# One-hot mixture of experts of layer 0: sorted token rows and indexed fetches in place of eight masked passes; and a later inversion in the small attentions

### Which function is being tuned?

```python
E, D, H = (8, 128, 512)
routing_logits = (x @ Wr + br) / TEMPERATURE
routing_probs = jax.nn.softmax(routing_logits, axis=-1)
indices = jnp.argmax(routing_probs, axis=-1)
out = jnp.zeros_like(x)
for i in range(num_experts):
    mask = (indices == i).astype(x.dtype)[..., None]
    xi = x * mask
    h = jax.nn.relu(xi @ W1[i] + b1[i])
    out = out + (h @ W2[i] + b2[i])
...
x = x + jnp.tanh(g_ffn[0]) * _L0_ffn_ref(_layernorm(x, axis=-1), ...)
```

### What does the change do?

Instead of eight masked passes over all tokens, `plan_sparse` computes the logits, the one-hot choice and, by products with a triangular and a constant matrix and a doubling sum over the 32 batches, each token's place in an order sorted by expert. Each expert's stretch is rounded up to whole tiles of 256 tokens, which makes 4096 / 256 + 7 = 23 tiles. The tokens are transposed to rows and written to DRAM by 32 indirect DMAs of GpSimd (128 rows of 512 bytes each). `experts_sparse` loads each tile's rows, fetches that tile's expert's weights by an indirect DMA (128 rows of 4,112 bytes, 526 KB), and computes both products with plain float32 matmuls; the hidden bias and rectifier are written as max(h + min(b, 0), -max(b, 0)), and the constants of the experts are added later. `collect_sparse` fetches the result rows by 32 more indirect DMAs, transposes them back and adds them to x. The DRAM copies that this needs (weights row by row, and zeros for the token rows) are made by DMAs queued in attention 0, and one small DMA in the plan block writes the biases. In `attention_small` the inversion of a group moves from batch step 4g+6 to 4g+8, the multiplication and addition from 4g+7 to 4g+9, and the last two groups are finished behind the loop.

```diff
-        return b // 4 - 1 if b % 4 == 3 and b >= 7 else None
+        return b // 4 - 2 if b % 4 == 1 and b >= 9 else None
@@ -1064,6 +1063,7 @@
                     multiply_values(b - 1, (2, 3))
                 if finished(b) is not None:
                     multiply_out(finished(b))
+            multiply_out(NG - 2)
-            normalise(NG - 1)
-            add_output(NG - 1)
+            for g in (NG - 2, NG - 1):
+                normalise(g)
+                add_output(g)
-                if b % 4 == 2 and b >= 6:
-                    invert(b // 4 - 1)
+                if b % 4 == 0 and b >= 8:
+                    invert(b // 4 - 2)
+            copy_output(NG - 2)
             invert(NG - 1)
             copy_output(NG - 1)
+TS = 256
+SH = TS // P
+
+
+def sparse_tiles(picks):
+
+    return (picks * T) // TS + E - 1
...
+def plan_sparse(nc, k, name, nt, loads):
...
+            pool.wait_ge(k.sp_zero_in, 16 * nt)
+            pool.wait_ge(places_ready, 1)
+            for b in range(B):
+                if b % TPG == 0:
+                    pool.wait_ge(stored_copy, b // TPG + 1)
+                pool.indirect_dma_start(k.sp_x_d[:, :], bass.IndirectOffsetOnAxis(k.sp_slot[:, b:b + 1], 0),
+                                        stage[b // TPG][:, b % TPG * P:(b % TPG + 1) * P], None).then_inc(scattered, 16)
+            pool.wait_ge(scattered, 16 * B)
+
+        @block.sync
+        def _(sp):
+            loads(sp)
+            for e in range(E):
+                dst = k.sp_w2[:, e * J * P:(e + 1) * J * P].rearrange("p (j c) -> p j c", j=J)
+                sp.dma_start(dst, by_chunk_rows(k.sp_w2_src[e])).then_inc(rows_out, 16)
+            sp.wait_ge(k.m0_in, k.m0_n)
+            sp.dma_start(k.sp_w_d[:, 2 * J * P:].rearrange("(e p) j -> p e j", e=E),
+                         k.b1_0[:, :].rearrange("p (e j) -> p e j", e=E)).then_inc(rows_out, 16)
+            sp.wait_ge(rows_out, 16 * (E + 1))
+            sp.wait_ge(k.sp_w_in, k.sp_w_n)
+
+        @block.tensor
+        def _(pe):
+            pe.wait_ge(k.m0_in, k.m0_n)
+            for b in range(B):
+                ins = pe.matmul(k.bank[0][:, b * E:(b + 1) * E], k.xn_t[:, b * P:(b + 1) * P], k.wr0[:, :], start=True, stop=True)
+            ins.then_inc(logits, 1)
+            pe.wait_ge(upper_ready, 2)
+            pe.matmul(k.bank[1][:, 0:P], k.mean[:, :], upper, start=True, stop=True).then_inc(iota_done, 1)
+            for g in range(G):
+                wait_past(pe, stored_copy, g - 3)
+                for i in range(TPG):
+                    at = g * GT + i * P
+                    ins = pe.transpose(k.bank[2 + g % 4][:, i * P:(i + 1) * P], k.xn_t[:, at:at + P], k.ident[:, :])
+                ins.then_inc(turned, 1)
+            pe.wait_ge(hot_ready, 1)
+            pe.matmul(k.bank[6][:, 0:B * E], upper, flat(hot), start=True, stop=True)
+            pe.matmul(k.bank[7][:, 0:B * E], k.mean[:, :], flat(hot), start=True, stop=True).then_inc(counted, 1)
...
+        @block.vector
...
+            step(dve.tensor_tensor(lb, la, each(k.iota[:, :], B), ALU.mult))
+            step(dve.tensor_reduce(s2, lb, AX.X, ALU.min))
+            dve.tensor_tensor(hot, each(k.iota[:, :], B), over(s2, E), ALU.is_equal).then_inc(hot_ready, 1)
+            dve.wait_ge(counted, 1)
+            step(dve.tensor_scalar(flat(tot), k.bank[7][:, 0:B * E], float(P), None, ALU.mult))
+            src, dst, d_ = tot, ca, 1
+            while d_ < B:
+                dve.tensor_copy(dst[:, 0:d_, :], src[:, 0:d_, :]).then_inc(small, 1)
+                n += 1
+                step(dve.tensor_tensor(dst[:, d_:, :], src[:, d_:, :], src[:, 0:B - d_, :], ALU.add))
+                src, dst, d_ = dst, (cb if dst is ca else ca), 2 * d_
+            cum = src
...
+            step(dve.tensor_tensor(owner, each(ends, nt), over(iota[:, 0:nt], E), ALU.is_le))
+            step(dve.tensor_reduce(ex, owner, AX.X, ALU.add))
+            step(dve.tensor_scalar(ex, ex, float(E - 1), float(P), ALU.min, ALU.mult))
+            step(dve.tensor_scalar(ex, ex, part, None, ALU.add))
+            step(dve.tensor_copy(k.sp_expert, ex))
+            step(dve.tensor_tensor(pos, three(k.bank[6][:, 0:B * E]), cum, ALU.add))
+            step(dve.tensor_tensor(pos, pos, tot, ALU.subtract))
+            step(dve.tensor_tensor(pos, pos, each(base, B), ALU.add))
+            step(dve.tensor_tensor(pos, pos, hot, ALU.mult))
+            step(dve.tensor_reduce(slot, pos, AX.X, ALU.add))
+            dve.tensor_copy(k.sp_slot, slot).then_inc(places_ready, 1)
+
+def experts_sparse(nc, k, name, nt):
...
+    NW, NX = 3, 3
...
+    with nc.Block() as block:
+        @block.gpsimd
+        def _(pool):
+            def fetch(t):
+                if t >= NW:
+                    pool.wait_ge(y_done, t - NW + 1)
+                    pool.wait_ge(bias_ready, 2 * (t - NW + 1))
+                pool.indirect_dma_start(wt[t % NW], None, k.sp_w_d[:, :],
+                                        bass.IndirectOffsetOnAxis(k.sp_expert[:, t:t + 1], 0)).then_inc(w_in[t % NW], 16)
+            for t in range(nt):
+                fetch(t)
+
+        @block.sync
+        def _(sp):
+            def rows_of(dram, t):
+                return dram[t * TS:(t + 1) * TS, :].rearrange("(s p) d -> p s d", s=SH)
+
+            def halves(tile):
+                return tile.rearrange("p (s d) -> p s d", s=SH)
+
+            def load(t):
+                if t >= NX:
+                    sp.wait_ge(tr_done, t - NX + 1)
+                sp.dma_start(halves(xs[t % NX]), rows_of(k.sp_x_d, t)).then_inc(x_in[t % NX], 16)
+
+            def save(t):
+                sp.wait_ge(y_ready, t + 1)
+                sp.dma_start(rows_of(k.sp_y_d, t), halves(ys[t % 2])).then_inc(y_out[t % 2], 16)
+            for t in range(nt):
+                load(t)
+                if t >= 2:
+                    save(t - 2)
+            save(nt - 2)
+            save(nt - 1)
+            for i in range(2):
+                sp.wait_ge(y_out[i], 16 * len(range(i, nt, 2)))
+
+        @block.tensor
+        def _(pe):
+            def turn(t):
+                pe.wait_ge(x_in[t % NX], 16 * (t // NX + 1))
+                if t >= 1:
+                    pe.wait_ge(x_ready, t)
+                for s in range(SH):
+                    ins = pe.transpose(X[:, s * P:(s + 1) * P], xs[t % NX][:, s * P:(s + 1) * P], k.ident[:, :])
+                ins.then_inc(tr_done, 1)
+
+            def first(t):
+                pe.wait_ge(w_in[t % NW], 16 * (t // NW + 1))
+                pe.wait_ge(x_ready, t + 1)
+                if t >= 1:
+                    pe.wait_ge(h_ready, J * t)
+                for j in range(J):
+                    pe.matmul(H[j][:, 0:TS], wt[t % NW][:, j * P:(j + 1) * P], xt[t % 2], start=True, stop=True).then_inc(h_done, 1)
+
+            def second(t):
+                if t >= 2:
+                    pe.wait_ge(y_ready, t - 1)
+                for j in range(J):
+                    pe.wait_ge(h_ready, J * t + j + 1)
+                for s in range(SH):
+                    for j in range(J):
+                        ins = pe.matmul(Y[t % 2][:, s * P:(s + 1) * P], ht[t % 2][:, j, s * P:(s + 1) * P],
+                                        wt[t % NW][:, (J + j) * P:(J + j + 1) * P], start=j == 0, stop=j == J - 1)
+                ins.then_inc(y_done, 1)
+
+            for e in range(E):
+                for j in range(J):
+                    at = (e * J + j) * P
+                    pe.matmul(C[:, 0:1], k.sp_w2[:, at:at + P], k.sp_relu_b[:, e * J + j:e * J + j + 1],
+                              start=e == 0 and j == 0, stop=False)
+            pe.matmul(C[:, 0:1], k.b2_8[:, :], k.ones8[:, :], start=False, stop=True).then_inc(c_done, 1)
+            turn(0)
+            for t in range(nt):
+                first(t)
+                if t + 1 < nt:
+                    turn(t + 1)
+                if t >= 1:
+                    second(t - 1)
+            second(nt - 1)
+
+        @block.vector
+        def _(dve):
+            def rectify(t):
+                w = wt[t % NW][:, 2 * J * P:]
+                if t >= 2:
+                    dve.wait_ge(h_ready, J * (t - 1))
+                dve.tensor_scalar(bias[t % 2][:, 0:J], w, 0.0, None, ALU.min).then_inc(bias_ready, 1)
+                dve.tensor_scalar(bias[t % 2][:, J:], w, -1.0, 0.0, ALU.mult, ALU.min).then_inc(bias_ready, 1)
+                dve.wait_ge(bias_ready, 2 * t + 2)
+                if t >= 2:
+                    dve.wait_ge(y_done, t - 1)
+                for j in range(J):
+                    dve.wait_ge(h_done, J * t + j + 1)
+                    dve.tensor_scalar(ht[t % 2][:, j, :], H[j][:, 0:TS], bias[t % 2][:, j:j + 1], bias[t % 2][:, J + j:J + j + 1],
+                                      ALU.add, ALU.max).then_inc(h_ready, 1)
+            dve.wait_ge(c_done, 1)
+            dve.tensor_scalar(k.sp_base, C[:, 0:1], k.gates[:, 4:5], None, ALU.mult).then_inc(c_ready, 1)
```

(216 more changed lines are left out.)

### Where does the old version spend its time?

One profiled execution on the slowest core, in us unless ns is written; L12 is line 12 of the kernel. 1 busy time (PEld: TensorE's weight loads), 2 busy tenths in 40 slices (PEclk: granted clock), 3 DMA queues, 4 the chain that ended last, 5 costly groups with the idle time before them and its releaser, 6 DMA issues. The chain is left out here.

```text
span 3803.3 us, 77715 instructions
## 1 busy us (share of the span) xinstructions
PE 3420.9 (90%) x26495; PEld 2687.8 (71%) x26590; DVE 2512.9 (66%) x4490; ACT 2483.6 (65%) x6381; POOL 514.4 (14%) x767
## 2 busy tenths in 40 slices
PE   7999988999876679779999989999899998889998
PEld 5888866777554345458888868888688886557776
DVE  4777758888454545367777757777566665567776
ACT  4777766888444424455555557777577776759997
POOL 2222210000111100100101012222122221001000
PEclk8999999999898689889999989999899999979999
DMA  3000000000222042100000000000000000000000
GB/s 87 1 0 0 0 1 17 12 11 1 72 67 54 16 112 57 47 17 9 17 8 9 0 7 0 0 0 0 1 1 0 0 0 0 1 12 12 17 6 22
DMA packets 92367, 65.92 MB, mean 17 GB/s; under 512 B 39896, under 2 KB 77472, under 8 KB 92192
## 3 DMA queue, kind: packets, MB, share of 16 engines
q1 hardware_dynamic: 92192, 63.59, 6.3%
HBM read 44.68 MB, written 18.89 MB: 17 GB/s over the span
## 5 line engine op out<-in xcount | busy, mean ns | idle before, releaser
L1651 DVE TENSOR_TENSOR f_h_lo<-f_h,f_h_hi 128x512 fp32r<-128x512 f32 x832 | 594.2, 717 | 173.3 <-ACT f_h_hi L1606 163.0
L1604 ACT ACTIVATE f_h<-score,b 128x512 f32<-128x512 f32 x544 | 377.8, 694 | 75.1 <-PE score L1507 50.3
L1606 ACT ACTIVATE f_h_hi<-score,b 128x512 fp32r<-128x512 f32 x544 | 375.9, 691 | 0.0
L1505 PE MATMUL score<-f_x_hi,f_w_hi 128*128 (+1 forms) x832 | 351.4, 422 | 15.3 <-DVE f_x_lo L1624 15.3
L1505 PE MATMUL bank<-f_h_hi,f_w_hi 128*128 128x512 f32 x832 | 326.6, 393 | 1.4 <-DVE f_h_lo L1651 1.0
L1507 PE MATMUL score<-f_x_lo,f_w_hi 128*128 (+1 forms) x832 | 327.1, 393 | 0.0
L1506 PE MATMUL score<-f_x_hi,f_w_lo 128*128 (+1 forms) x832 | 325.6, 391 | 0.0
L1507 PE MATMUL bank<-f_h_lo,f_w_hi 128*128 128x512 f32 x832 | 324.4, 390 | 0.0
L1506 PE MATMUL bank<-f_h_hi,f_w_lo 128*128 128x512 f32 x832 | 323.5, 389 | 0.0
L1596 ACT ACTIVATE f_silu<-score 128x512 f32<-128x512 f32 x256 | 153.2, 599 | 220.5 <-PE score L1507 220.3
L749 ACT ACTIVATE work_layer<-work_layer 128x128 f32<-128x128 f32 x512 | 199.1, 397 | 123.1 <-DVE work_layer L695 123.1
(11 more groups left out here) (337 smaller groups left out, 8461.6 us busy)
## 6 DMA issues: line engine op xcount, KB each, us to landing
qk_rows<-work_layers SPq DMA_DIRECT2D x16, 512.0 KB, 4.6
work_layers<-qk_rows SPq DMA_DIRECT2D x128, 64.0 KB
o_rows<-work_layers SPq DMA_DIRECT2D x128, 64.0 KB
work_layers<-o_rows SPq DMA_DIRECT2D x32, 256.0 KB, 3.0
raw_experts<-in_L_ffn_W SPq DMA_DIRECT2D x16, 256.0 KB, 3.0
raw_experts<-in_L_ffn_We SPq DMA_DIRECT2D x16, 256.0 KB, 2.9
work_layer<-in_x SPq DMA_DIRECT2D x8, 256.0 KB, 3.5
work_layer<-in_ctx SPq DMA_DIRECT2D x8, 256.0 KB, 3.7
```

What stands on the lines that cost most here:

```text
L1505: pe.matmul(bank, wh[:, at:at + P], hi, start=first, stop=False)
L1604: act.activation(slot(h, j % NH), HBANK[j], fn, bias=f.b1[:, at:at + 1]).then_inc(h_ready, 1)
L1606: act.activation(slot(hh, j), HBANK[j], fn, bias=f.b1[:, at:at + 1]).then_inc(hi_ready, 1)
L1651: dve.tensor_tensor(slot(hl, j), slot(h, j % NH), slot(hh, j).bitcast(F32), ALU.subtract).then_inc(lo_ready, 1)
```

### How fast was the old version?

| | |
|---|---|
| runs | 3806.25 us median of 3 (3804.93 to 3808.74) |
| profiled execution | 3804.99 us, its span 3803.3 us |
| PE busy | 3420.9 us, 90% of the span |
| PE weight load busy | 2687.8 us, 71% |
| DVE busy | 2512.9 us, 66% |
| ACT busy | 2483.6 us, 65% |
| POOL busy | 514.4 us, 14% |
| mean granted TensorE clock | 0.947 of full |
| DMA | 65.92 MB, mean 17 GB/s |

### What was expected?

TensorE was taken to bound the masked feed-forward; 408.5 us with routing would give way to 257 us, a gain of 151 us. With 9 us from the inversion, 3806 - 151 - 9 = 3646 us, 8 in 10 between 3590 and 3715.

### What happened to the run time?

The edit saved 3.1% of the run time.

| | before | changed |
|---|---|---|
| median | 3806.78 us (3804.93 to 3808.74, 4 runs) | 3689.64 us (3679.2 to 3694.03, 4 runs) |
| ratio | 1 | 0.9688 (95%: 0.9667 to 0.9709) |
| span of the profiled execution | 3803.3 us | 3692.3 us |
| mean granted TensorE clock | 0.947 | 0.923 |
| DMA moved | 65.92 MB | 93.32 MB |

A forecast was written before the change was run, and what follows sets the result against it.

The forecast's parts named there:

- What goes: Masked feed-forward, bound by TensorE for 370 of 377 us, plus 31.5 us of routing before it: 408.5 us removed.
- Planning and the indirect DMAs: Sparse stage: 33 us to the first scatter; 32 scatters at a guessed 1.2 us each, 38 us, and 2 to land.
- The time per tile: Sparse tiles: three weight buffers limit the 526 KB fetches, about 5.5 us per tile, 127 us for 23.
- TensorE's work per tile: Each tile's four 256-column products, eight 128-column products and two transposes: 4 x 0.46 + 10 x 0.26 = 4.4 us.
- The fill: Start and end of the sparse tiles: 8 us to fill and drain, on top of 127 us.
- The later inversion: Attentions: removes up to 20 us of ScalarE waits in layer 1, less in layer 2, only partly on path; 9 us.
- The way that was named to a slower kernel: Sparse stage: 3 us per indirect DMA (192 us), 9 us per tile for weights (207 us); near 3842 us; slower 0.03.

### Why was the prediction right in direction and size of the whole, and wrong in its two parts?

The kernel went from 3806.8 to 3689.6 us, 117 us faster; 3646 us had been forecast, with a range of 3590 to 3715 us. The gain has two sources. The stage between the two layer norms took 343.2 us in place of 415.3 us, as 23 tiles stand in place of 64 masked steps (72 us), and the attentions of layers 1 and 2 became 43 us shorter, because of ScalarE's 15 waits for the sums to come back from DRAM (54.5 us) only 2 are left (6.9 us); the stages behind them took 4 us more. The forecast sum was off by 44 us, out of two larger errors of opposite sign.

**What goes: right.** TensorE bound the masked feed-forward (busy for 370 of 377 us), and 408.5 us of routing and feed-forward were put down as removed. The sparse stage that stands there takes 336.6 us, which by this count is a gain of 71.9 us; the next layer norm began to write 72.0 us earlier in the trace.

**Planning and the indirect DMAs: right, the issue time by a guess.** 33 us to the first scatter were forecast and 33.4 measured. The guess of 1.2 us per indirect DMA compares with 1.26 us; scattering came to 44.7 us against 40, collecting and the block's end to 48.1 against 49.

**The time per tile: wrong, and this is the failed step.** The forecast said that the three weight buffers bind at 5.5 us per tile. The period was 8.8 us, and the cause was the order of one queue. SyncE, which issues the loads and saves, waits for the results of tile t-2 before it issues their save, and the load of the token rows of tile t+1 stands behind that wait. TensorE in turn has the transpose of these rows ahead of a second product that it could already do. So every tile pays one after another, in a period taken from the middle of the trace, 3.57 us of transposes and second product, 0.42 us of copy, 0.43 us for the save's issue and 4.39 us for the load. With only these loads moved ahead of the saves the kernel took 3596.5 us, 93 us less (89 us of them in the sparse stage), at 4.4 us per tile; with only six weight buffers in place of three the period stayed near 8.8 us until the last fetch was made. The three buffers do bind, as forecast, but behind the rows and lightly: with both edits the period was 3.73 us and the kernel took 3584.3 us. The forecast had counted the three weight buffers and the bytes, and had not followed the order in which SyncE's waits come. The 22 distances from the first tile's transpose to the last one's took 183.7 us instead of 22 x 5.5 = 121 us, which is 63 of the missing 79 us.

Two things made the gap as long as it was. The row load is issued within 0.6 us of the weight fetch (526 KB) and landed after 4.3 us; with no fetches after the third tile it landed after 2.3 us, and the period was 5.6 us. The Trainium skill ("DMA: Bandwidth & Descriptors", the section SWDGE vs HWDGE vs iDMA) says that software and hardware queues feed the same 16 engines, which take turns between them; the two landing times agree with that. And TensorE's clock was 0.80 of full over the tiles, between its levels of 1.2 and 2.4 GHz, with a gap in every period; the eight output products took 3.1 us behind a gap and 1.95 us at clock 1.00.

**TensorE's work per tile: somewhat too high.** 4.4 us were forecast from plain float32 products elsewhere in the kernel (0.92 us for 512 columns, 0.26 us for 128). With no gap the tile took 3.73 us. From start to start that was 1.73 us for the four products of 256 columns (1.84 forecast), 0.22 us for the two transposes (0.52) and 1.79 us for the eight products of 128 columns (2.08). The larger part of the error is the transposes, which were priced like products: each shows as one record and not as two, and took 0.11 us. The rest is in how the records were used: the duration of a run of a few records includes the tail of the last, and the forecast took it for a rate.

**The fill: wrong by 10 us.** 8 us were put down for fill and drain. TensorE first made the 33 small products for the constants, 13.8 us at half clock after 55 us of idleness, and the first rows and weights had landed well before they ended. With these products moved into the scatter phase, the first tile's hidden product came 5.5 us after the first load instead of 15.5 us.

**The later inversion: right in direction, wrong in size by a factor of about five.** 9 us were forecast. The two attentions became 43 us shorter between the two traces. With only the old schedule put back the changed kernel takes 3739.6 us, 50 us more, and 48.6 us more in the two attentions. The forecast's step was that 20 us of waits stood in layer 1 and less in layer 2, and that only part of them lay on the path. The 20 us were 6 waits in a window of 180 us; over both attentions ScalarE waited 54.5 us, 15 times, for the sums to come back from DRAM. In layer 1 nearly all of it lay on the path: of ScalarE's 33.6 us TensorE shared 30.0 us, as the exponentials of the next batch stand behind the inversion in ScalarE's order and TensorE waits for them (4.0 us up to 1083 us, behind a wait of ScalarE that ended at 1081 us). Of TensorE's 30.0 us 3.2 were left in the changed kernel. The clock that fell behind these waits, to 0.73 in the ten microseconds after 1084 us, was a second cost, at which the forecast put nothing: over the products of the stage it rose from 0.89 to 0.94, and TensorE was busy for 190.4 us with the same number of products in place of 202.2 us. The waits that went (26.8 us) and the shorter busy time (11.8 us) make 38.6 us, near the gain of 36.6 us in that attention. In layer 2 the forecast's step held: ScalarE waited 20.9 us, TensorE only 7.9 us, its busy time stayed at 252 us, and the gain was 6.4 us. What the tails behind the loop cost is contained in these numbers and was not measured by itself.

**The sum.** In the sparse stage 79 us of the forecast gain stayed away: 63 us between the tiles, 13 us in front of the first and behind the last (26.7 us against 14), 5 us in the scatters, and -1 us in the rest. The attentions gave 34 us more than forecast, and the stages behind them took 4 us more, so the time fell into the range. That is luck: with the sparse stage as it was and 9 us from the attentions it would have been near 3724 us (3689.6 + 34), outside the range. The way that was named to a slower kernel, 3 us per indirect DMA and 9 us per tile for its fetched weights, had the size of its second half right (8.8 us) and not the reason, as the rows and not the weights set it, and its first half did not come (1.26 us).

### What carries over to other kernels?

Follow the waits in each issuing queue in order: a load that stands behind a save's wait is not a prefetch, whatever number of buffers it has. Here moving the row loads ahead of that wait was worth 93 us with no other edit, more than the rest of the sparse design had brought. When a wait stands on an engine that feeds TensorE, count it over every stage where it occurs, look in each at how long TensorE itself stands still behind it (30.0 of 33.6 us in layer 1, 7.9 of 20.9 us in layer 2), and add what the clock loses there.

### What was not expected of the hardware?

- A transfer of 128 KB in 512-byte rows landed 2.3 us after issue with no weight fetch beside it and 4.3 us when a 526 KB indirect fetch was issued 0.6 us ahead of it.
- An indirect DMA took GpSimd 0.94 to 0.96 us and a further 0.30 us before the next, whether its 128 rows had 512 or 4,112 bytes.
- With a gap of 3.2 us (mean) in every 8.8 us period TensorE's mean granted clock was 0.80; with a gap of 1.5 us in every 5.6 us it was 0.96.
